# A graph-attention layer that loads its adjacency matrix by quarters of the sources

### What is the reference?

```python
def layer0(h, adj, W, a):                       # H = 4 heads of 64
    Wh = (h @ W).reshape(n, H, 64)
    e_i = einsum('nhd,hd->nh', Wh, a[:, :64]);  e_j = einsum('nhd,hd->nh', Wh, a[:, 64:])
    e = leaky_relu(e_i[:, None, :] + e_j[None, :, :], 0.2) + adj[:, :, None]
    e = where(adj == 0, -inf, e)
    alpha = softmax(e, axis=1)
    return elu(einsum('ijh,jhd->ihd', alpha, Wh).reshape(n, 256))
x = layernorm(x + layer0(x, adj, W, a))
# layer 1: softmax over j of adj[i, j] * (x @ H_v)[j] where adj != 0, times x
x = layernorm(x + layer1(x, adj, H_v))
```

### Which lines change?

Layer 0 loads adj in the windows that layer 1 uses: each quarter of the partitions holds 32 destinations of a block, over a quarter of the sources. VectorE turns 32x32 blocks of a pair of chunks straight into PSUM (`at`, two buffers); ScalarE takes exp from there into SBUF (`G`, four buffers) with a row sum beside it; VectorE masks with (at != 0) * G in one pass. The weighing on VectorE covers heads 0 to 2 and reads G from SBUF; GpSimd weighs head 3, and TensorE waits for both. TensorE's block transposes, the marking and adding on VectorE and GpSimd, and the second load of adj with its row maxima are gone. The shift of the exponent is one value for all rows: it begins as the maximum over the first slab's rows, and is raised after each slab by the logarithm of the largest row sum so far, spread over the partitions through DRAM. The x loads of the projection, the store of the factors a and the score stage between the layers follow the new order of the sources.

```diff
-def load_adj_group(sp, R, adj, row, g):
-
-    col = (g % NGR) * CG * P
-    sp.dma_start(R.G[:, g % RING, :, :], adj[bass.ds(row, SUP), col:col + CG * P].rearrange("(t p) j -> p t j", p=P)
-                 ).then_inc(R.group_loaded[g % RING], 16)
-
-
-def load_window(sp, R, adj, row, w):
+def load_window(sp, R, adj, row, w, loaded):
 
     for q in range(Q):
         sp.dma_start(R.win[q * 32:(q + 1) * 32, w % RING, :, :],
                      adj[bass.ds(row, SUP), q * QW + w * WJ:q * QW + (w + 1) * WJ].rearrange("(b i) j -> i b j", i=32)
-                     ).then_inc(R.window_loaded[w % RING], 16)
+                     ).then_inc(loaded[w % RING], 16)
 
 
 def factors(nc, sh, F, R, V, adj):
...
+            def load(s, k):
+                gate(sp, turned, s * PAIRS + WP * (k - RING + 1), sp_passed)
+                load_window(sp, R, adj, (s + k // NW) * SUP, k % NW, R.loaded0)
+
+            def spread_top(s):
+                gate(sp, top_made, s + 1, sp_passed)
+                sp.dma_start(sh.top_dram.rearrange("o p -> p o"), top[:, :]).then_inc(top_stored, 16)
+                gate(sp, top_stored, s * 16 + 16, sp_passed)
+                sp.dma_start(tops[:, :], sh.top_dram.to_broadcast([P, P])).then_inc(tops_loaded, 16)
 
...
+            def turn(s, g):
+                if g % WP == 0:
+                    k = g // WP
+                    need(dve, window_loaded[k % RING], s * (NW // RING * 16 * Q) + 16 * Q * (k // RING + 1))
+                need(dve, g_made, s * PAIRS + (g - 1))
+                dve.transpose(at[g % 2][:, :, :].rearrange("p h (b i) -> p b h i", b=WB),
+                              win[:, g // WP % RING, :, g % WP * 64:(g % WP + 1) * 64].rearrange("p b (h i) -> p b h i", h=2)
+                              ).then_inc(turned, 1)
+
+            def mask(s, g):
+                need(dve, exp_made, s * PAIRS + (g + 1))
+                dve.scalar_tensor_tensor(out=G[:, g % RING, :, :], in0=at[g % 2][:, :, :], scalar=0.0, in1=G[:, g % RING, :, :],
+                                         op0=ALU.not_equal, op1=ALU.mult).then_inc(g_made, 1)
+
             def weigh(s, c):
                 need(dve, at_act, s * T + (c + 1))
-                need(dve, at_pool, s * T + (c + 1))
-                need(dve, gt_made, s * T + (c + 1))
-                w = W[:, c % RING, :, :]
+                need(dve, g_made, s * PAIRS + (c // 2 + 1))
+                w = W[:, c % RING, 0:H - 1, :]
                 dve.scalar_tensor_tensor(out=w, in0=w, scalar=1.0,
-                                         in1=gT[c % RING][:, :].unsqueeze(1).to_broadcast([P, H, SUP]),
+                                         in1=G[:, c // 2 % RING, c % 2, :].unsqueeze(1).to_broadcast([P, H - 1, SUP]),
                                          op0=ALU.max, op1=ALU.mult).then_inc(w_made, 1)
 
-            def hide_zeros(s, g, it):
-                n = s * (NGR * IT) + (g * IT + it)
-                need(dve, adj_loaded[g % RING], s * 32 + 16 * (g // RING + 1))
-                need(dve, hidden, n - 1)
-                dve.tensor_scalar(hide[:, it % 2, :], G[:, g % RING, it, :], 0.0, HIDDEN,
-                                  ALU.is_equal, ALU.mult).then_inc(hide_made, 1)
-
-            def row_max(s, m):
-                need(dve, mx_loaded[m % 2], (s - 1) * (NMX * 8) + 16 * (m // 2 + 1))
-                dve.reduce_max(mx_part[:, m:m + 1], mx_in[:, m % 2, :], AX.X).then_inc(mx_read, 1)
-
-            def finish_max(s, parts):
-                dve.drain()
-                dve.tensor_reduce(mx4[:, :], parts, AX.X, ALU.max)
-                dve.drain()
-                need(dve, nm_taken, s)
-                dve.tensor_scalar(nm_next[:, :], mx4[:, :], 0.0, -1.0, ALU.max, ALU.mult).then_inc(nm_made, 1)
-                dve.drain()
-                dve.tensor_tensor(out=sh.low[:, :], in0=sh.low[:, :], in1=nm_next[:, :], op=ALU.min)
+            def take_top(s):
+                need(dve, exp_made, s * PAIRS + TOP_AT + 2)
+                dve.reduce_max(top[:, :], F.sums[:, :], AX.X).then_inc(top_made, 1)
+
+            def grow(s):
+                need(dve, tops_loaded, s * 16 + 16)
+                dve.reduce_max(grown[:, :], tops[:, :], AX.X)
+                dve.drain()
+                dve.tensor_scalar(grown[:, :], grown[:, :], 1.0, None, ALU.max).then_inc(grown_made, 1)
 
...
                 for c in range(T):
+                    g = c // 2
+                    if c == 2 * TOP_AT:
+                        take_top(s)
+                    if c % 2 == 0 and g + 2 < PAIRS:
+                        turn(s, g + 2)
+                    elif c % 2 == 0 and not last:
+                        turn(s + 1, g + 2 - PAIRS)
                     weigh(s, c)
-                    g = c // CG + 2
-                    if c % 2 == 1 and not (last and g >= NGR):
-                        hide_zeros(s, g, c % CG // 2)
-                    if max_slot(c) is not None and not last:
-                        row_max(s + 1, max_slot(c))
-                    if c == 55 and not last:
-                        finish_max(s + 1, mx_part[:, :].rearrange("p (t q) -> p t q", t=IT))
+                    if c % 2 == 0 and g + 1 < PAIRS:
+                        mask(s, g + 1)
+                    elif c % 2 == 0 and not last:
+                        mask(s + 1, 0)
+                    if c == 45:
+                        grow(s)
...
-                pool.tensor_scalar(W[:, c % RING, H - 1, :], ab[:, H - 1, :], F.t[:, c, H - 1:H], 0.0,
-                                   ALU.mult, ALU.add).then_inc(at_pool, 1)
-
-            def hide_add(s, g, it):
-                n = s * (NGR * IT) + (g * IT + it)
-                need(pool, hide_made, n + 1)
-                pool.tensor_tensor(out=G[:, g % RING, it, :], in0=G[:, g % RING, it, :], in1=hide[:, it % 2, :],
-                                   op=ALU.add).then_inc(hidden, 1)
+                pool.tensor_scalar(W[:, c % RING, H - 1, :], ab[:, H - 1, :], F.t[:, c, H - 1:H], 1.0,
+                                   ALU.mult, ALU.max).then_inc(at_pool, 1)
+
+            def weigh_last(s, c):
+                need(pool, at_pool, s * T + (c + 1))
+                gate(pool, g_made, s * PAIRS + (c // 2 + 1), pool_passed)
+                pool.tensor_tensor(out=W[:, c % RING, H - 1, :], in0=W[:, c % RING, H - 1, :], in1=G[:, c // 2 % RING, c % 2, :],
+                                   op=ALU.mult).then_inc(last_made, 1)
 
...
-                    outer(s, c)
-                    g = (c + 2) // CG + 1
-                    if c % 2 == 0 and not (last and g >= NGR):
-                        hide_add(s, g, (c + 2) % CG // 2)
+                    if c + 1 < T:
+                        outer(s, c + 1)
+                    elif not last:
+                        outer(s + 1, 0)
+                    weigh_last(s, c)
...
-            def exponentiate(s, g, it):
-                n = s * (NGR * IT) + (g * IT + it)
-                need(act, hidden, n + 1)
-                act.activation(G[:, g % RING, it, :], G[:, g % RING, it, :], ACT.Exp, bias=nm[:, it:it + 1], scale=1.0
-                               ).then_inc(g_made, 1)
-
-            def take_max(s):
-                need(act, g_made, s * (NGR * IT))
-                need(act, nm_made, s + 1)
-                act.activation(nm[:, :], nm_next[:, :], ACT.Copy).then_inc(nm_taken, 1)
+            def exponentiate(s, g):
+                need(act, turned, s * PAIRS + (g + 1))
+                if g == TOP_AT + 2:
+                    need(act, top_made, s + 1)
+                need(act, w_made, s * T + 2 * (g - RING + 1))
+                need(act, last_made, s * T + 2 * (g - RING + 1))
+                act.activation(G[:, g % RING, :, :], at[g % 2][:, :, :], ACT.Exp, bias=nm[:, 0:1], scale=1.0,
+                               accum_out=F.sums[:, g:g + 1]).then_inc(exp_made, 1)
+
+            def raise_max(s):
+                need(act, grown_made, s + 1)
+                act.activation(log_grown[:, :], grown[:, :], ACT.Ln)
+                act.drain()
+                act.activation(nm[:, :], log_grown[:, :], ACT.Identity, bias=nm[:, 0:1], scale=-1.0)
                 act.drain()
 
...
-                    g = c // CG + 1
-                    if c == T - 5 and not last:
-                        take_max(s + 1)
-                    if c % CG >= CG - IT and not (last and g >= NGR):
-                        exponentiate(s, g, c % CG - (CG - IT))
+                    g = c // 2 + 2
+                    if c % 2 == 1 and g < PAIRS:
+                        exponentiate(s, g)
+                    elif c % 2 == 1:
+                        if g == PAIRS:
+                            raise_max(s)
+                        if not last:
+                            exponentiate(s + 1, g - PAIRS)
...
-            def turn(s, c):
-                if c % CG == 0:
-                    need(pe, g_made, s * (NGR * IT) + (c // CG + 1) * IT)
-                need(pe, w_made, s * T + (c - RING + 1))
```

(136 more changed lines are left out.)

42 lines of the change are left out of this document (16 added, 26 removed).

### What did one profiled run look like?

One profiled execution on the slowest core, in us unless ns is written; L12 is line 12 of the kernel. 1 busy time (PEld: TensorE's weight loads), 2 busy tenths in 40 slices (PEclk: granted clock), 3 DMA queues, 4 the chain that ended last, 5 costly groups with the idle time before them and its releaser, 6 DMA issues. The chain is left out here.

```text
span 5743.0 us, 87810 instructions
## 1 busy us (share of the span) xinstructions
PE 5456.3 (95%) x29264; PEld 2735.3 (48%) x29264; DVE 4651.5 (81%) x3988; ACT 3451.9 (60%) x5003; POOL 2413.2 (42%) x2448
## 2 busy tenths in 40 slices
PE   5899999999999999999999999985999999999998
PEld 4233223232232322322323223324888888888887
DVE  5889889898898898988989889764777777777775
ACT  2667667676676766766767667752444444444443
POOL 1656566565565665655656556550000000000000
PEclk8899999999999999999999999997999999999999
DMA  5544444444444444444444444229988888888883
GB/s 194 190 151 165 149 151 164 151 153 159 151 163 149 147 169 138 173 140 152 163 151 149 164 155 163 89 52 159 184 159 162 164 159 162 165 161 159 162 165 72
DMA packets 476492, 879.51 MB, mean 153 GB/s; under 512 B 24768, under 2 KB 336704, under 8 KB 475968
## 3 DMA queue, kind: packets, MB, share of 16 engines
q1 hardware_dynamic: 475968, 873.07, 57.5%
HBM read 856.03 MB, written 16.91 MB: 152 GB/s over the span
## 5 line engine op out<-in xcount | busy, mean ns | idle before, releaser
L924 ACT ACTIVATE l_W<-l_ab,fac_t 128x512 f32<-128x512 f32 x3072 | 1995.0, 712 | 1079.8 <-PE l_den L1013 1023.9
L761 DVE SCALAR_TENSOR_TENSOR l_W<-l_W,l_gT 128x2048 f32<-128x2048 f32 x1024 | 2325.9, 2278 | 66.9 <-POOL l_W L851 41.4
L1011 PE MATMUL l_acc<-l_W,V 128*64 128x512 f32 x8192 | 2009.1, 612 | 69.4 <-DVE l_W L761 69.2
L1272 PE MATMUL l_acc<-l_x,l_w 128*128 128x257 f32 x8192 | 1782.0, 380 | 66.1 <-DMA l_x<-x_dram 57.3
L1272 PEld LDWEIGHTS l_acc<-l_x,l_w 128*128 128x128 f32 x8192 | 1556.7, 190 | 291.3 <-issue 59.5
L1238 ACT ACTIVATE l_w<-l_at,neg_bound,sq 128x512 f32<-128x512 f32 x1024 | 777.2, 806 | 1009.2 <-PE l_acc L1272 978.4
L851 POOL TENSOR_SCALAR l_W<-l_ab,fac_t 128x512 f32<-128x512 f32 x1024 | 775.1, 757 | 1397.6 <-PE l_den L1013 1269.5
L857 POOL TENSOR_TENSOR adj_ring<-adj_ring,l_hide 128x1024 f32<-128x1024 f32 x512 | 1236.7, 2415 | 5.4 <-DVE l_hide L769 5.4
L1013 PE MATMUL l_den<-l_W,fac_z 128*32 128x512 f32 x8192 | 1094.4, 606 | 0.0
L1176 DVE SCALAR_TENSOR_TENSOR l_w<-l_at,l_w 128x1024 f32<-128x1024 f32 x512 | 623.6, 1218 | 481.6 <-ACT l_w L1238 481.6
L1011 PEld LDWEIGHTS l_acc<-l_W,V 128*64 128x64 f32 x8192 | 500.8, 137 | 842.2 <-issue 751.9
(11 more groups left out here) (93 smaller groups left out, 988.0 us busy)
## 6 DMA issues: line engine op xcount, KB each, us to landing
adj_ring<-in_adj_dram SPq DMA_DIRECT2D x128, 2048.0 KB, 7.8
adj_ring<-in_adj_dram SPq DMA_DIRECT2D x512, 512.0 KB, 9.0
l_mx_in<-in_adj_dram SPq DMA_DIRECT2D x480, 512.0 KB, 3.7
f_first<-in_adj_dram SPq DMA_DIRECT2D x32, 512.0 KB, 4.6
l_ab<-a_dram SPq DMA_DIRECT2D x64, 256.0 KB, 5.2
f_x_in<-in_x_dram SPq DMA_DIRECT2D x16, 512.0 KB, 5.2
E<-in_x_dram SPq DMA_DIRECT2D x64, 128.0 KB, 3.2
x_dram<-l_y SPq DMA_DIRECT2D x64, 128.0 KB, 3.6
```

The lines of the kernel that those rows point to most:

```text
L761: dve.scalar_tensor_tensor(out=w, in0=w, scalar=1.0, in1=gT[c % RING][:, :].unsqueeze(1).to_broadcast([P, H, SUP]), op0=ALU.max, op1=ALU.m ...
L924: last = act.activation(W[:, c % RING, h, :], ab[:, h, :], ACT.Copy, scale=F.t[:, c, h:h + 1])
L1011: pe.matmul(acc[h // 2][half, :], V[:, c, h, :], W[:, c % RING, h, :], start=(c == 0), stop=(c == T - 1))
L1272: mm = pe.matmul(acc[b][it][:, 0:D + 1], w[:, g % RING, h * SUP + it * P:h * SUP + (it + 1) * P], X1[:, c, :], start=(c == 0), stop=(c == ...
```

### How fast was the old version?

| | before |
|---|---|
| median of three runs | 5746.53 us (5745.7 to 5748.32) |
| the profiled execution | 5744.64 us, span 5743.0 us |
| PE busy, all of the span | 5456.3 us (95%) |
| DVE busy | 4651.5 us (81%) |
| ACT busy | 3451.9 us (60%) |
| POOL busy | 2413.2 us (42%) |
| 2000 to 3000 us (inside layer 0): PE, DVE, ACT, POOL busy | 960.7, 885.5, 695.9, 601.7 us |
| the same stretch: granted clock, weighings (L761) begun | 0.98, 275 |
| 4000 to 5000 us (inside layer 1): PE, DVE busy; clock | 1000.0, 724.1 us; 1.00 |
| GpSimd's head-3 product L851, 128x512, mean | 757 ns |
| ScalarE's product L924, 128x512, mean | 712 ns |
| ScalarE's exp L932, 128x1024, mean | 1134 ns |

### What was predicted before the run?

Layer 0's bound was to pass from TensorE to VectorE: 3.0 us per chunk, with waits and boundary about 3.2 us against 3.49 us, gaining about 310 us; projection and score stage lose some 10 us. Forecast 5430 us, range 5310 to 5610 us.

### Faster or slower?

Run time went up by 22.7%.

The kernel after takes 7048.35 us (median of four runs, 7032.87 to 7066.93) against 5746.34 us before: a ratio of 1.2266, 95% interval 1.2235 to 1.2298. Nearly all of it lies in layer 0. Its weighings run from 161 us to 5117 us of the span, 4956 us for 1024 chunks or 4.84 us each; before, they ran from 166 us to 3851 us, 3685 us or 3.60 us each, and not only to about 3740 us as said ahead of the prediction. That is 1270 us more. The rest of the program is some 40 us longer: layer 1, whose work the change leaves as it was, takes 1832 us instead of 1791 us from its first product to its last, and why is open.

What follows compares the result with a forecast made beforehand.

Steps and rivals of the forecast that it cites:

- a lighter TensorE: Layer 0: block transposes of 0.59 us per chunk leave TensorE, which made a chunk every 3.45 us.
- VectorE as the new bound: Layer 0: the bound passes from TensorE to VectorE at 3.0 us per chunk, just above TensorE's floor of 2.86 us.
- the forecast had 2.0 us: Layer 0, GpSimd's work per chunk: 0.76 us for its product and about 1.25 us for its weighing.
- GpSimd needs 0.76 us for its product: Layer 0, GpSimd's product: claimed to take 0.76 us per chunk after the change.
- About 1.25 us for its weighing: Layer 0, GpSimd's weighing: claimed about 1.25 us per chunk, by half of 2415 ns.
- I allow 0.1 to 0.15 us per chunk: Layer 0: GpSimd's elu and layer-norm steps now and then hold TensorE, allowed 0.1 to 0.15 us per chunk.
- 3 to 5 us per slab for the boundary: Slab boundary: GpSimd's next product awaits a factor row before the last weighing, ScalarE takes a logarithm; 3 to 5 us.
- TensorE's floor of 2.86 us per chunk: Layer 0, TensorE: without 0.59 us of transposes, a chunk needs at least 2.86 us.
- VectorE's 3.0 us per chunk: Layer 0, VectorE: 5.95 us per pair of chunks, less 0.25 us overlap, plus 0.3 us outputs: 3.0 us per chunk.
- the forecast had 3.2 us: Layer 0: about 3.2 us per chunk including waits and slab boundary, against 3.49 us before.
- 1024 chunks in some 3575 us: Layer 0 before the change: 1024 chunks in some 3575 us, taken as 3.49 us per chunk.
- The way to a slower end: Layer 0: GpSimd's weighing takes twice 1.25 us, in lock step with TensorE; 3.7 us per chunk, about 5950 us; slower 0.10.

### Why was the prediction wrong?

5430 us was forecast (5310 to 5610 us), a gain through a lighter TensorE with VectorE as the new bound; the kernel took 7048 us. **The main cause is that the change puts GpSimd into the chain of every chunk with about 4.1 us of work, 2445 ns for the product and 1653 ns for the weighing, where the forecast had 2.0 us.** With the output steps that is 898 us busy in 1000 us. Two things make the 4.1 us, and each is large: the product's second step became a max, and VectorE's weighing became an instruction with two SBUF inputs. With the first alone undone (add 0.0 again, so head 3's max is left out) the kernel took 6250.5 us, with the second alone undone (the second input read from PSUM, so the weights are not the exponentials) 6120.4 us in one run, and with both undone 5612.8 us. These kernels price the causes; they do not compute the layer. A third, smaller part is the order of the output steps: moved later alone they gave 6901.0 us, and with the other two undone as well the kernel took 5306.9 us. The parts overlap, so their shares depend on the order in which they are undone.

- **"GpSimd needs 0.76 us for its product": this step failed first.** The figure was that of a product with add 0.0, and the diff makes it mult and then max. The new form took 1.99 us while VectorE was idle, and 2042 ns on average when it alone was put into the kernel before, which became 206 us slower by it (one run). In the kernel after, undoing it was worth 798 us; with the hold-ups gone as well, 508 us.
- **"About 1.25 us for its weighing": right alone, wrong beside VectorE.** Alone it takes 1.27 us. But when VectorE's weighing took its second input from SBUF, the two engines' instructions waited for each other: GpSimd's weighing averaged 1653 ns, its product 0.45 us more than alone, VectorE's weighing 1865 ns instead of 1740 ns. With that input taken from PSUM the three averaged 1280, 1994 and 1740 ns, and the kernel was 928 us faster. The forecast carried over durations that were measured while VectorE's weighing read one input from PSUM. The rule that the Trainium skill gives in "SBUF — State Buffer", section "Who interferes with whom", for two SBUF inputs beside a GpSimd instruction that reads SBUF was borne out for GpSimd's instructions that start inside VectorE's weighing (the product took 1.99 us alone and 3.42 us on average over the 315 that started so); a product that was already running hardly held VectorE up (513 of 560 weighings that started then took 1.9 us or less).
- **"I allow 0.1 to 0.15 us per chunk" for output steps that hold TensorE: too small, and the wrong wait.** It had GpSimd's own output steps hold TensorE, because GpSimd could run only one chunk ahead. What stood still was VectorE: its layer-norm statistics at chunk 17 wait for GpSimd's residual step at chunk 19. Before, that step came behind GpSimd's product of chunk 19; now it comes behind the product of chunk 20 and the weighing of chunk 19, some 4.1 us of work for each chunk: 899 us of idle time on VectorE, against 108.5 us before. With the other two causes removed GpSimd was quick again, its products started as soon as TensorE left them a buffer, three chunks ahead, and the wait was still there; moving the steps later then gave 306 us, 0.30 us per chunk.
- **"3 to 5 us per slab for the boundary": too small.** With all three undone, the two chunks at one boundary took 12.01 and 9.96 us, 16.3 us over two at 2.86 us. The same boundary before took 12.74 and 3.61 us, 9.4 us over its 3.45 us. So some 7 us per slab were added. The wait was seen (GpSimd's next product, put ahead of the last weighing, waits for a new factor row: 11.9 us there), its size was not; the 7.4 us for which GpSimd then issued nothing was not in the sum. Moving that product was not tried.
- **TensorE's floor of 2.86 us per chunk was right.** With the three causes gone, row sums follow each other in 2.86 to 2.87 us for long stretches. VectorE's 3.0 us per chunk was right too: it was busy 925 us in 1000 us with 313 weighings, 2.96 us for each. All in, a chunk then took 3.18 us where the forecast had 3.2 us; that this agrees so well is in part chance, since the waits of the output steps had been taken out and the boundary cost more than was allowed.
- **"1024 chunks in some 3575 us" before: misread.** The trace has them from 166 to 3851 us, 3685 us or 3.60 us per chunk, 110 us more: 3.45 us inside a slab, and over 12 us once at its boundary. With that base the same 3.2 us would have given about 5350 us. The forecast's own figures give some 5450 us, not 5430 us. Both slips are small beside the 1618 us by which the kernel was slower than forecast.
- **The way to a slower end was named too small.** It had GpSimd in lock step with TensorE and 5950 us, by a weighing of twice 1.25 us. The engine and the lock step were right; the weighing grew to 1.65 us only, and the product, taken as safe, to 2.45 us.

The clock added to it, as a consequence; how much was not measured. TensorE was busy 687 us of 1000 us where it had been busy 961 us, and the granted clock of that stretch fell from 0.98 to 0.87. With all three causes undone, products that followed 7.3 us of idle time ran at a granted clock of 0.52, near the lower of the two levels (1.2 GHz), and took 3.68 us in place of 1.94 us.

### What carries over to other kernels?

When a diff moves an engine from the side into the chain of every step, cost each of its instructions anew, in the very operations of the diff; one changed operator, with its constant, was worth 508 to 798 us here. When an input of VectorE moves from PSUM to SBUF, look for what GpSimd does at that moment, since durations from the old layout no longer hold for either engine. And when an engine that could run ahead loses its lead, look through the fixed order of the others for steps that wait for it at a later point of its own order.

### What did the runs show of the hardware that was not expected?

- GpSimd's tensor-scalar on 128x512 f32 took 0.69 us undisturbed as mult and add, and 1.98 to 2.00 us as mult and max. In the trace of the kernel after, min and then max with constants on 128x256 took 0.40 us, so the max alone does not make it slow; which pairs are slow was not tried.
- GpSimd's product as mult and add, one tensor input from SBUF, went from 0.7 to 2.1 us on average when it started inside VectorE's weighing with two SBUF inputs. VectorE's mask, one input from PSUM and one from SBUF, and its transposes held nothing up: with the weighing's second input in PSUM, every one of the 1024 products, as mult and max, took 1.98 to 2.04 us.
- The hold-up is not the same both ways. In the kernel after, VectorE's weighing was longer by 0.2 to 1.1 us in all 140 cases in which it started with more than 0.3 us of GpSimd's weighing (two SBUF inputs) still to run, and took 1.9 us or less in 513 of the 560 in which it started inside GpSimd's product (one tensor input). Why was not examined.
- With all three causes undone, GpSimd issued nothing for 7.3 to 7.6 us behind a weighing, with no wait in the profile, at 13 of the 15 boundaries between slabs: at those where the loop over the slabs starts its next pass, and not at its entry and its end. The cause was not examined.
